# Transformer block on eight cores: value products of a self pair in one visit, part of the operands unsplit in fp32, and a new order of steps

### What is the reference?

```python
def _attention(xq, xkv, wq, wk, wv, wo, bo):
    q, k, v = heads(xq @ wq), heads(xkv @ wk), heads(xkv @ wv)
    attn = softmax(einsum('bihd,bjhd->bhij', q, k) * D_HEAD ** -0.5)
    return merge(einsum('bhij,bjhd->bihd', attn, v)) @ wo + bo
h = _layernorm(x, ln1_g, ln1_b)
x = _attention(h, h, sa_wq, sa_wk, sa_wv, sa_wo, sa_bo) + x
h = _layernorm(x, ln2_g, ln2_b)
x = _attention(h, cond_emb, ca_wq, ca_wk, ca_wv, ca_wo, ca_bo) + x
h = _layernorm(x, ln3_g, ln3_b)
p = h @ ff_w1 + ff_b1
a, gate = p[..., :D_FF], p[..., D_FF:]
x = a * gelu(gate) @ ff_w2 + ff_b2 + x
```

### What was edited?

The steps are written out in a new order. The eight P steps of each self pair stand together. The queries of pairs 8, 11, 12 and 13, the output products of pairs 5, 7, 8, 12 and 15 and the first gate product are made in fp32 from the unsplit operands, and their roundings and subtractions are left out. The constant fills of the self keys and queries are done in two halves, the second after the first keys. Weights of the values and x are laid out in memory so that a load is one stretch per partition. Some loads stand earlier or later, and the warm-up products before the first keys are 13 and 6 instead of 10 and 14.

```diff
-    do(("ring", FIRST_RING), ("warm", 10, PV_BANK), ("fill",), ("stats", 0), ("root", 0), ("centre", 0), ("split", "qk", 0))
-    do(("turn", 0, 0), ("turn", 0, 1), ("h_low", 0), ("h_low", 1), ("split", "wv", 0), ("warm", 14, PV_BANK), ...)
+    do(("ring", FIRST_RING), ("warm", 13, PV_BANK), ("fill", 0), ("stats", 0), ("root", 0), ("centre", 0), ("turn", 0, 0), ("turn", 0, 1))
+    do(("split", "qk", 0), ("h_low", 0), ("h_low", 1), ("split", "wv", 0), ("warm", 6, PV_BANK), ...)
...
-        do(("P", J, 0), ("P", J, 1), ("P", J, 2), ("P", J, 3))
-        ...
-            do(("Y", J - 1), ("load", "o", J - 1 + NO))
-            do(("Q", J + 2), ("Q_low", J + 2), ("K", J + 2, 1), ("K_low", J + 2, 1), ("K_again", J + 2, 1), ...)
-        ...
-            do(("P", J, 4), ("P", J, 5), ("P", J, 6), ("P", J, 7), ("D", J))
...
+    do(("S", 3, 0), ("X", 4, 0), ("S", 3, 1), ("S", 3, 2), ("X", 4, 1), ("S", 3, 3), ("X", 4, 2), ("S", 3, 4), ("S", 3, 5), ("X", 4, 3), ("split", "qk", 6))
+    do(("S", 3, 6), ("normalise", 2), ("S", 3, 7), ("K_again", 5, 0), ("o_high", 2), ("X", 4, 4), ("o_low", 2), ("K", 5, 0), ("X", 4, 5))
+    do(("K", 5, 1), ("split", "o", 4), ("X", 4, 6), ("X", 4, 7), ("Y", 2), ("columns", 4), ("load", "qk", 9), ("move", 4), ("Q", 5), ...)
+    do(("K_low", 5, 0), ("K_low", 5, 1), ("load", "ca_wk"), ("P", 3, 0), ("P", 3, 1), ("P", 3, 2), ("P", 3, 3), ("P", 3, 4), ("P", 3, 5))
+    do(("P", 3, 6), ("P", 3, 7), ("D", 3), ("Q_low", 5), ("X", 5, 0))
...
+WHOLE_PAIRS = (8, 11, 12, 13)
+WHOLE_OUTPUTS = (5, 7, 8, 12, 15)
+WHOLE_GATE = 1
...
             def Q(item):
...
+                    if G in WHOLE_PAIRS:
+                        own = h_full[:, 0, k * OWN:(k + 1) * OWN] if G else h_full[:, k, 0:OWN]
+                        pe.wait_ge(s_hf, h_parts(("turn_own", 0) if G else ("turn", 0, k), k))
+                        pairs = [(w_of(qk_raw, G, "q")[:, k, :], own)]
+                    else:
+                        pairs = three(w_of(qk_hi, G, "q")[:, k, :], w_of(qk_lo, G, "q")[:, k, :], hi[:, k, 0:OWN], lo[:, k, 0:OWN])
...
             def Y(item):
...
+                if G in WHOLE_OUTPUTS:
+                    pe.wait_ge(s_on, G + 1)
+                    pe.wait_ge(s_o[G % NO], 16 * (G // NO + 1))
...
+                    if G in WHOLE_OUTPUTS:
+                        pairs = [(o_n[G % 2][:, rows], o_raw[:, G % NO, :])]
...
             def up(f, gate):
...
+                whole = gate and f == 0
...
+                    if whole:
+                        pe.wait_ge(s_hf, h_parts(("turn_own", 1), k))
+                        pairs = [(w1_raw[:, k, cols], h_full[:, 1, k * OWN:(k + 1) * OWN])]
...
-            def fill_self():
+            def fill_self(h):
                 pool.wait_ge(s_ident, 1)
-                for h in range(2):
-                    other, r = HALF[1 - h], slice(ROW[h], ROW[h] + 1)
-                    fill(q_self[other, :, 1, h, :], 0.0)
...
+                other, r = HALF[1 - h], slice(ROW[h], ROW[h] + 1)
+                fill(q_self[other, :, 1, h, :], 0.0)
...
-        "sa_wv": _tiles(w["sa_wv"]), "ca_wk": _tiles(w["ca_wk"], PC), "ca_wv": _tiles(w["ca_wv"], PC),
+        "sa_wv": np.stack([_tiles(np.ascontiguousarray(w["sa_wv"][:, c * BANK:(c + 1) * BANK])) for c in range(2)]), ...
...
-        x = np.ascontiguousarray(np.roll(w["x"][b], -part * OWN, axis=0))
+        x = np.ascontiguousarray(np.roll(w["x"][b], -part * OWN, axis=0).reshape(4, 2, P, DM).transpose(0, 2, 1, 3))
```

More of the change, by code:

```diff
@@ new lines, in schedule @@
+    do(("split", "qk", 0), ("h_low", 0), ("h_low", 1), ("split", "wv", 0), ("warm", 6, PV_BANK), ("stats", 1), ("root", 1), ("centre", 1))
+    do(("K", 0, 0), ("K_low", 0, 0), ("K_again", 0, 0), ("Q", 0), ("load", "qk", 4), ("turn", 1, 0), ("turn", 1, 1), ("V", 0, 0), ("h_low", 2))
+    do(("V", 0, 1), ("h_low", 3), ("Q_low", 0), ("split", "qk", 1), ("fill", 1), ("X", 0, 0), ("K", 0, 1), ("X", 0, 1), ("X", 0, 4), ("V", 0, 2))
+    do(("K_low", 0, 1), ("K_again", 0, 1), ("X", 0, 5), ("V", 0, 3), ("bias", 0), ("X", 0, 2), ("X", 0, 3), ("X", 0, 6), ("X", 0, 7), ("columns", 0))
@@ new lines, in schedule @@
+    do(("K", 1, 0), ("move", 0), ("K", 1, 1), ("Q", 1), ("K_again", 1, 0), ("K_low", 1, 0), ("split", "wv", 1), ("K_low", 1, 1), ("load", "qk", 5))
+    do(("Q_low", 1), ("K_again", 1, 1), ("table", "Exp"), ("V", 0, 4), ("split", "qk", 2))
+    do(("ring", RING))
+    do(("S", 0, 0), ("K_again", 2, 0), ("V", 0, 5), ("X", 1, 0), ("S", 0, 1), ("V", 0, 6), ("S", 0, 2), ("V", 0, 7), ("X", 1, 1), ("X", 1, 2))
+    do(("X", 1, 3), ("S", 0, 3), ("V", 1, 0), ("X", 1, 4), ("X", 1, 5), ("S", 0, 4), ("S", 0, 5), ("S", 0, 6), ("S", 0, 7), ("K", 2, 0), ("X", 1, 6))
@@ new lines, in schedule @@
+    do(("X", 1, 7), ("columns", 1), ("K_low", 2, 0), ("P", 0, 0), ("move", 1), ("P", 0, 1), ("K_again", 2, 1), ("P", 0, 2), ("P", 0, 3), ("P", 0, 4))
+    do(("P", 0, 5), ("P", 0, 6), ("P", 0, 7), ("D", 0), ("split", "o", 0), ("Q", 2), ("K", 2, 1), ("load", "qk", 6), ("split", "ctx"), ("split", "qk", 3))
+    do(("S", 1, 0), ("S", 1, 1), ("Q_low", 2), ("V", 1, 1), ("K_low", 2, 1), ("X", 2, 0), ("split", "o", 1), ("V", 1, 2), ("X", 2, 1), ("X", 2, 2))
+    do(("recip", 0), ("S", 1, 2), ("S", 1, 3), ("normalise", 0), ("S", 1, 4), ("o_high", 0), ("X", 2, 3), ("S", 1, 5), ("S", 1, 6), ("X", 2, 4))
@@ new lines, in schedule @@
+    do(("X", 2, 5), ("V", 1, 3), ("S", 1, 7), ("o_low", 0), ("K", 3, 0), ("X", 2, 6), ("X", 2, 7), ("columns", 2), ("recip", 1), ("P", 1, 0))
+    do(("P", 1, 1), ("P", 1, 2), ("P", 1, 3), ("P", 1, 4), ("P", 1, 5), ("P", 1, 6), ("P", 1, 7), ("D", 1), ("K_low", 3, 0), ("Q_low", 3))
+    do(("K_again", 3, 0), ("Q", 3), ("move", 2), ("load", "o", 5), ("split", "qk", 4), ("normalise", 1), ("K_low", 3, 1), ("K", 3, 1), ("Y", 0))
+    do(("S", 2, 0), ("V", 1, 4), ("S", 2, 1), ("S", 2, 2), ("split", "o", 2), ("S", 2, 3), ("X", 3, 0), ("S", 2, 4), ("V", 1, 5), ("X", 3, 1))
@@ new lines, in schedule @@
+    do(("X", 3, 2), ("o_low", 1), ("K_again", 3, 1), ("load", "qk", 7), ("S", 2, 5), ("X", 3, 3), ("o_high", 1), ("S", 2, 6), ("X", 3, 4))
+    do(("V", 1, 6), ("X", 3, 5), ("S", 2, 7), ("load", "o", 6), ("K_low", 4, 0), ("K_again", 4, 0), ("K", 4, 0), ("X", 3, 6), ("Q", 4), ("X", 3, 7))
+    do(("Q_low", 4), ("load", "qk", 8), ("Y", 1), ("split", "qk", 5), ("columns", 3), ("K_low", 4, 1), ("split", "o", 3), ("move", 3), ("K", 4, 1))
+    do(("V", 1, 7), ("P", 2, 0), ("P", 2, 1), ("P", 2, 2), ("P", 2, 3), ("P", 2, 4), ("P", 2, 5), ("K_again", 4, 1), ("load", "o", 7), ("P", 2, 6))
@@ new lines, in schedule @@
+    do(("P", 2, 7), ("D", 2), ("recip", 2))
+    do(("S", 3, 0), ("X", 4, 0), ("S", 3, 1), ("S", 3, 2), ("X", 4, 1), ("S", 3, 3), ("X", 4, 2), ("S", 3, 4), ("S", 3, 5), ("X", 4, 3), ("split", "qk", 6))
+    do(("S", 3, 6), ("normalise", 2), ("S", 3, 7), ("K_again", 5, 0), ("o_high", 2), ("X", 4, 4), ("o_low", 2), ("K", 5, 0), ("X", 4, 5))
+    do(("K", 5, 1), ("split", "o", 4), ("X", 4, 6), ("X", 4, 7), ("Y", 2), ("columns", 4), ("load", "qk", 9), ("move", 4), ("Q", 5), ("load", "ca_wv"))
+    do(("K_low", 5, 0), ("K_low", 5, 1), ("load", "ca_wk"), ("P", 3, 0), ("P", 3, 1), ("P", 3, 2), ("P", 3, 3), ("P", 3, 4), ("P", 3, 5))
@@ new lines, in schedule @@
+    do(("P", 3, 6), ("P", 3, 7), ("D", 3), ("Q_low", 5), ("X", 5, 0))
+    do(("S", 4, 0), ("S", 4, 1), ("X", 5, 1), ("X", 5, 2), ("K_again", 5, 1), ("S", 4, 2), ("recip", 3), ("S", 4, 3), ("S", 4, 4), ("normalise", 3))
+    do(("S", 4, 5), ("X", 5, 3), ("X", 5, 4), ("o_high", 3), ("S", 4, 6), ("S", 4, 7), ("K", 6, 0), ("o_low", 3), ("load", "o", 8), ("X", 5, 5))
+    do(("K_again", 6, 0), ("X", 5, 6), ("X", 5, 7), ("columns", 5), ("split", "qk", 7), ("move", 5), ("load", "qk", 10), ("K_again", 6, 1))
@@ new lines, in schedule @@
+    do(("Y", 4), ("X", 6, 7), ("columns", 6), ("move", 6), ("K_again", 7, 1), ("K_low", 7, 0), ("Q", 7), ("add", 5, 6), ("split", "o", 6))
+    do(("Q_low", 7), ("add", 5, 7), ("K", 7, 1), ("load", "qk", 11), ("split", "ca_wv", 1), ("K_low", 7, 1), ("P", 5, 0), ("P", 5, 1), ("P", 5, 2))
+    do(("P", 5, 3), ("P", 5, 4), ("P", 5, 5), ("P", 5, 6), ("P", 5, 7))
+    do(("S", 6, 0), ("X", 7, 0), ("S", 6, 1), ("X", 7, 1), ("D", 5), ("recip", 5), ("S", 6, 2), ("X", 7, 2), ("S", 6, 3), ("S", 6, 4), ("S", 6, 5))
@@ new lines, in schedule @@
+    do(("X", 7, 3), ("normalise", 5), ("X", 7, 4), ("X", 7, 5), ("X", 7, 6), ("S", 6, 6), ("X", 7, 7), ("columns", 7), ("S", 6, 7), ("load", "w2"))
+    do(("add", 6, 5), ("add", 6, 6), ("add", 6, 7), ("Y", 5), ("split", "qk", 9), ("P", 6, 0), ("P", 6, 1), ("P", 6, 2), ("P", 6, 3), ("P", 6, 4))
+    do(("P", 6, 5), ("P", 6, 6), ("P", 6, 7), ("D", 6), ("split", "ff", 0), ("recip", 6))
+    do(("S", 7, 0), ("move", 7), ("load", "o", 10), ("normalise", 6), ("S", 7, 1), ("S", 7, 2), ("S", 7, 3), ("S", 7, 4), ("S", 7, 5), ("o_low", 6))
@@ new lines, in schedule @@
+    do(("cross_S", 0, 0), ("cross_S", 0, 1), ("cross_X", 3, 0), ("cross_X", 3, 1), ("Q", 12), ("move", 11), ("Q_low", 12))
```

(87 more changed lines are left out.)

69 lines of the change are left out of this document (45 added, 24 removed).

### Where does the old version spend its time?

The page is one execution under the profiler, slowest core; times in us unless marked ns, Lnnn a source line. Parts: engine busy times, 40 slices in busy tenths (PEclk is TensorE's granted clock), DMA queues, the critical chain, the costliest instruction groups (busy, mean ns, idle before and its releaser), DMA issues.

```text
span 242.7 us, 4461 instructions; the slowest of 8 cores (241.8 to 242.7 us)
## 1 busy us (share of the span) xinstructions
PE 226.9 (93%) x1522; PEld 182.1 (75%) x1522; DVE 181.0 (75%) x315; ACT 143.7 (59%) x293; POOL 137.1 (56%) x116
## 2 busy tenths in 40 slices
PE   7399799999999999999999998999889999988995
PEld 7298588877777877778686775886568777678994
DVE  1896867598864866989999998358786998765543
ACT  2046568664654655647565572948988976646431
POOL 8740403995970981876969396987316558822000
PEclk9769999999999999999999999999999999999999
DMA  4994323023023013038630471009420011000001
GB/s 114 252 269 121 89 41 91 3 45 86 3 65 86 1 36 96 0 82 188 165 90 3 109 196 22 3 0 267 165 47 2 3 24 43 3 0 3 0 3 43
DMA packets 14917, 17.36 MB, mean 72 GB/s; under 512 B 6032, under 2 KB 10864, under 8 KB 14448
## 3 DMA queue, kind: packets, MB, share of 16 engines
q1 hardware_dynamic: 14752, 17.07, 28.1%
q10 hardware_dynamic: 144, 0.01, 0.1%
HBM read 12.58 MB, written 0.26 MB: 53 GB/s over the span
## 4 chain that ended last, share of the span: by engine, by line
PE 68%; DVE 17%; ACT 7%; issue 4%; DMA 2%; POOL 1%; DVEq 0%; ACTq 0%; POOLq 0%
PE psum L563 47%; PE psum L669 9%; PE psum L636 5%; DVE recip L978 3%; PE psum L812 3%; DVE max_parts L953 2%; DMA probs<-in_x 2%; DVE keys L937 2%; PE psum L783 2%; ACT queries L1112 2%; ACT keys L1095 1%; DVE h_full L902 1%; ACT queries_late L1112 1%; DVE cross_keys L1009 1%; DVE prob_sums L973 1%
## 5 line engine op out<-in xcount | busy, mean ns | idle before, releaser
L1140 ACT ACTIVATE probs<-psum 128x512 f32<-128x512 f32 (+1 forms) x80 | 44.2, 595 | 19.5 <-PE psum L563 17.0
L1267 POOL TENSOR_TENSOR prob_sums<-prob_sums,probs 128x512 f32<-128x512 f32 x39 | 50.6, 1298 | 5.6
L953 DVE TENSOR_REDUCE max_parts<-psum 128x1 f32<-128x512 f32 x64 | 41.4, 678 | 12.7 <-PE psum L636 12.6
L563 PEld LDWEIGHTS psum<-queries,keys 128*128 128x128 f32 x256 | 35.6, 189 | 5.2 <-issue 2.7
L563 PE MATMUL psum<-queries,keys 128*128 128x256 f32 x256 | 38.4, 286 | 0.1
L978 DVE RECIPROCAL recip<-psum 128x256 f32<-128x256 f32 x16 | 28.1, 1753 | 6.1 <-PE psum L563 5.9
L669 PE MATMUL psum<-probs,values 128*64 128x256 f32 x256 | 31.1, 385 | 0.0
L1112 ACT ACTIVATE queries<-psum 64x256 fp32r<-64x256 f32 x48 | 18.1, 378 | 15.4 <-PE psum L563 14.9
L937 DVE TENSOR_TENSOR keys<-psum,keys 64x512 fp32r<-64x512 f32 x32 | 22.0, 688 | 6.5 <-ACT keys L1095 6.1
L563 PE MATMUL psum<-h_both,pair_wqk_hi 128*128 128x512 f32 (+1 forms) x96 | 26.4, 363 | 0.1
L1267 POOL TENSOR_TENSOR prob_sums<-probs 128x512 f32<-128x512 f32 (+1 forms) x12 | 15.5, 1289 | 19.3 <-ACT probs L1140 19.3
(11 more groups left out here) (115 smaller groups left out, 469.2 us busy)
## 6 DMA issues: line engine op xcount, KB each, us to landing
keys<-keys SPq DMA_DIRECT2D x32, 128.0 KB, 2.3
pair_wqk<-in_qk_self SPq DMA_DIRECT2D x8, 256.0 KB, 4.2
w<-in_ff_w SPq DMA_DIRECT2D x1, 2048.0 KB, 10.5
probs<-in_x SPq DMA_DIRECT2D x4, 256.0 KB, 5.5
wv<-in_sa_wv SPq DMA_DIRECT2D x2, 512.0 KB, 8.8
pair_wo<-in_sa_wo SPq DMA_DIRECT2D x8, 128.0 KB, 8.3
pair_wqk<-in_q_cross SPq DMA_DIRECT2D x8, 128.0 KB, 2.5
pair_wo<-in_ca_wo SPq DMA_DIRECT2D x8, 128.0 KB, 3.1
```

The source lines that it names most:

```text
L563: mm = pe.matmul(out_ap, w, x, start=first and i == 0, stop=last and i == len(pairs) - 1, skip_group_check=True)
L953: dve.tensor_reduce(m_part[:, h, t, half:half + 1], psum[:, bank_of(item), :], AX.X, ALU.max).then_inc(s_x_read, 1)
L1140: act.activation(prob(U)[0:n, :], psum[0:n, bank, :], ACT.Exp, scale=SCALE).then_inc(s_exp, 1)
L1267: pool.tensor_tensor(total, first, prob(U)[0:n], ALU.add).then_inc(s_acc, 1)
```

### What were the times without the change?

| what | value |
| --- | --- |
| time, median of 3 runs | 245.06 us (244.99 to 245.22) |
| the profiled execution: its time, its span | 244.74 us, 242.7 us |
| TensorE (PE) busy | 226.9 us, 93% |
| VectorE, ScalarE, GpSimd busy | 75%, 59%, 56% |
| TensorE busy in 0 to 22, 160 to 180, 222 to 243 us | 16.55, 17.83, 17.70 us |
| chain that ended last: TensorE, VectorE, ScalarE | 68%, 17%, 7% |
| additions of probabilities on GpSimd, 128x512 | 39, 1298 ns each |
| rounding and subtracting one self pair's attention output | 0.42 us each |

### What was predicted before the run?

TensorE, busy for 226.9 of 242.7 us, was taken to bound the kernel. Own work +0.8, waits -2.6, start-up -1.5 and small waits -1.0 gave -4.3 us, so 240.8 us, range 237.0 to 244.6.

### Faster or slower?

Faster: a run takes 4.0% less time than it did.

The changed kernel took 235.43 us (median of 4 runs, 234.35 to 236.12) against 245.12 us, a ratio of 0.960 (95% interval 0.956 to 0.964): 9.7 us or 4.0% faster, beyond the range that was given.

What follows compares the result with a forecast made beforehand.

Steps and rivals of the forecast that it cites:

- four terms: Whole kernel: TensorE's own work +0.8 us, ended waits -2.6, start-up -1.5, small hidden waits -1.0.
- The start-up: Before the first keys: half the fills, a split behind the centring and contiguous loads bring them some 1.5 us forward.
- One visit per self pair: Value products on TensorE: one visit less in each of eight pairs removes about 1.2 us.
- The fp32 products: Four queries, five outputs, one gate: two products each, replacing fp32r ones, add 20 x 0.1 = 2 us on TensorE.
- ended waits: TensorE's waits at pair 8's query, first gate, last output and a denominator: 2.6 us counted as going.
- The wait ahead of a denominator: On TensorE: the 0.8 us ahead of a denominator may go with the new order.
- Small waits within the stages: Small waits hidden in the self and cross pairs: put at 1 us less.
- The strongest rival: Self pairs: denominators wait for GpSimd's additions, 0.8 us in seven pairs, adding 5.6 us to 246.4 us; slower 0.09.
- That parts could be priced one by one: Whole kernel: own work, waits, start-up and small waits each got a figure, and these were added to -4.3 us.

### Why was the prediction wrong: the direction held, the size did not?

The forecast was 4.3 us less from four terms; 9.7 us less were measured. The main cause of the outcome is a set of small stretches of standing or draining of TensorE that the change removed together. In the order of their size on a core with an undisturbed clock: 3.2 us before the first keys, 2.5 us in self pairs 0 to 6, 2.1 us between pair 7 and the first cross scores, 1.4 us in the cross pairs and 0.55 us before the feed-forward network. With the new start-up, one visit of value products instead of two in four pairs, and the unsplit operands put into the order before, the kernel took 240.2 us, so about half of the gain exists without the new order. The other 4.7 us came only with it.

- **The start-up, forecast 1.5 us, measured 3.2 us: this step failed in size.** Half the fills behind the first keys was named, but the sum had no row for what the fills cost: four centring instructions on VectorE took 3.65 us in the kernel before, beside GpSimd's fills, and 1.38 us in the changed one. With the fills together again in the changed kernel they took 4.53 us and the kernel 237.96 us, 2.5 us more. The Trainium skill (SBUF — State Buffer, "Who interferes with whom") has this as a rule: VectorE's tensor_scalar can run in a mode that uses the port pair shared with GpSimd, and then one blocks the other for a whole instruction. The trace agrees: of the four instructions two were held, and each of these ended 0.15 us after a fill of 1.8 us did.
- **One visit per self pair, forecast 1.2 us, worth 2.1 us: failed in size and in number.** A visit is a run of value products, which use 64 columns where their neighbours use 128. The sum took 0.10 us for entering and guessed 0.05 for leaving, in eight pairs. With one visit in the order before, each of the three pairs without a new wait was 0.35 us shorter. The starts in the trace show the parts: the product ahead of a visit holds TensorE 0.10 us longer, the first value product 0.05, the last one 0.10 and the first product behind it 0.11. The self pairs lost six visits, not eight: from 15 to 9, as pair 7 had one before and a denominator now stands alone. Six times 0.35 us are 2.1 of the 2.5 us that pairs 0 to 6 lost; of the rest, about 1.2 us by difference are shorter small standstills, and 0.8 us went the other way, in a longer wait of pair 6. The Trainium skill (TensorEngine Tiling (Array Packing), "Key Properties") says that changing the tiling mode drains TensorE; the trace shows a loss at both edges.
- **The fp32 products, forecast 2 us more in ten groups: about right.** An fp32 query of two products took 0.68 us from its start to that of the next product, against 0.70 for six fp32r ones, and the product behind it held TensorE 0.19 us longer: 0.16 us, and up to 0.27 in other places, where 0.2 was taken. The error was on the other side: what the missing roundings and subtractions free. In the order before, the unsplit operands shortened the cross pairs by 1.4 us and the way to the first gate by 0.5 us, 1.9 us after their own price; forecast were 2.4 us in ended waits less 2 us of price, 0.4 in all. One of these waits did not even end: the query of pair 8 had waited 0.8 us for the low part of h and then waited 0.7 us for h itself.
- **The wait ahead of a denominator, which was to go, and the stretch behind pair 7: failed.** The waits named in the forecast add up to 3.2 us, of which it counted 2.6. The wait ahead of the denominator of pair 6 grew from 0.8 to 1.6 us: a GpSimd subtraction of 2.66 us ran beside VectorE's three additions there, and one of them took 2.73 us instead of 0.69. Small waits within the stages were put at 1 us; between pair 7 and the first cross scores alone 2.1 us went. There, five products before held TensorE 0.5 to 0.9 us longer than the same kind does elsewhere, 3.5 us in all, and two after, 1.8 us; apart from that 1 us the sum had a term for one of the five alone.
- **The strongest rival, that denominators would wait for GpSimd's additions and cost 5.6 us, fell.** No such wait appeared in pairs 0 to 5. But another wait decided the experiment: with one visit in the order before, the kernel took 251.0 us because in three pairs the second half of the keys waited 1.8 us for the PSUM bank of the first. The new order deals that half another bank.
- **That parts could be priced one by one: held only in part.** With the old order and unsplit operands the kernel took 247.4 us, with the new order and every operand split 247.5, with the new order and two visits 243.3. Each of the three costs time against the changed kernel, two of them more than the whole gain. In the first the reason is in the main a collision: a removed split let GpSimd start a subtraction 3 us earlier, beside three additions of VectorE that then took 4.68 us instead of 2.65; with that subtraction later the additions took 2.65 us again and the kernel 245.1 us. The Trainium skill (SBUF — State Buffer, "Who interferes with whom") has this case too: a VectorE instruction with two inputs from SBUF contends with a GpSimd instruction that reads SBUF.

What stays open: how the 4.7 us of the new order divide among its steps. By stage, on cores with an undisturbed clock, they lie between the first keys and the first scores (1.8 us), in pairs 3 to 6 (1.5 us) and between pair 7 and the first cross scores (2.8 us); of single causes only the wait for the second half of the first keys (1.4 us down to 0.2) and two more single visits (about 0.7 us at 0.35 each) are known.

### What carries over to other kernels?

When an engine that feeds the critical one runs the same instruction at different speeds, look for the partner it shares a port with, and move the partner's work that nobody waits for. Price a change of tile shape on TensorE at both edges, from the starts of the four instructions around it. And where the order of steps is tight, removing work from a side engine can lose time, since its next step starts earlier and may collide: read what comes forward before counting the gain, and change the order together with the work.
